# Zero stores and scatters one at a time, and the near bias as one product, in an attention and expert layer

## The edit

The nine zero stores of 512 KB, which ScalarE issued one after the other before its first item, become items of the list: three after the drain of v0, and one after the gate product of each later sequence but the last. The 64 scatters, two a step from step 12 to step 43, become one a step from step 8 to step 71. The six routing pieces go to steps 0 to 5 in place of every second step from 1 to 11. The expert stage starts at step 80 (FFN_AT) in place of 78, and its first loads go to steps 76 and 77. The store of an attention result (ZS) is placed by step, 4 steps after its product was listed. The near bias is added with one product with the whole 128x128 identity for each tile, in place of four with 32-column slices of it.

```diff
--- before.py
+++ after.py
@@ -32,7 +32,7 @@
 JP = JG + 1
 NW = 4
 LV = 3
-FFN_AT, FFN_STEP = 3 * NK + 6, 11
+FFN_AT, FFN_STEP = 3 * NK + 8, 11
 XC_AT, XC_STEP = 12 * NK + 4, 12
 BS = 4
 POOL_SET = 1
@@ -96,19 +96,21 @@
                     its.append(("FL", n + i + NW))
 
     its.extend([("LA", 0), ("LP", 0, 1), ("LB", 0), ("M", "xT0"), ("D", "xT0"), ("GT", 0)])
+    zeros = [("Z", i) for i in range(NZ)]
     both("k0", "ks0")
     its.extend([("SK", 0), ("LA", 1), ("LA", 2), ("LA", 3)])
-    its.extend([("M", "v0"), ("D", "v0")])
+    its.extend([("M", "v0"), ("D", "v0")] + zeros[0:3])
     both("q0", "qs0")
     its.extend([("SQ", 0), ("LP", 1, 4)])
     its.extend([("LA", 4), ("LA", 5), ("LA", 6), ("LA", 7), ("LP", 4, 8)])
     both("qr0", "qr1", "qr2", "qr3")
     its.extend([("SB", 0), ("LS", 0), ("LS", 1), ("LS", 2), ("VZ", 0), ("VZ", 1)])
+    zeros = zeros[3:]
     for c in range(1, B):
-        its.extend([("LB", c), ("M", f"xT{c}"), ("D", f"xT{c}"), ("GT", c)])
+        its.extend([("LB", c), ("M", f"xT{c}"), ("D", f"xT{c}"), ("GT", c)] + zeros[c - 1:c])
         if c == 3:
             its.extend([("LX", 1), ("LS", 3), ("LS", 4), ("LS", 5)])
-    route = {1: 0, 3: 1, 5: 2, 7: 3, 9: 4, 11: 5}
+    route = {i: i for i in range(6)}
     bursts = {}
     for q in range((NBLK + BS - 1) // BS):
         p = FFN_AT + FFN_STEP * q
@@ -160,15 +162,16 @@
             its.extend([("RV", u - 1), ("M", f"rs{u - 1}"), ("D", f"rs{u - 1}")])
         if k == 16 and u and u % 2 == 0:
             side.extend([f"o{u // 2 - 1}"])
+            due.append((p + 4, ("ZS", u // 2 - 1)))
         if p in route:
             if route[p] == 3:
                 both("tot0")
             its.append(("RT", route[p]))
-        if 12 <= p < 44:
-            its.append(("SC", p - 12))
-        if p == 58:
+        if 8 <= p < 8 + 2 * NT:
+            its.append(("SC", p - 8))
+        if p == FFN_AT - 4:
             its.append(("W2",))
-        if p == 60:
+        if p == FFN_AT - 3:
             its.extend([("FX", 0)] + [("FL", i) for i in range(NW)])
             both("fT0")
             its.append(("FX", 1))
@@ -421,6 +424,10 @@
                     sp.wait_ge(m_filled[n % NM], n // NM + 1)
                     sp.wait_ge(vT_ready, b)
                     sp.dma_start(xnT[:, :], xnT_d[b]).then_inc(xnT_in, 16)
+                elif x_[0] == "ZS":
+                    b = x_[1]
+                    sp.wait_ge(z_ready, b + 1)
+                    sp.dma_start(z_d[b].rearrange("p (t d) -> p t d", t=NI), xb[:, :, :]).then_inc(z_out, 16)
                 elif x_[0] == "W2":
                     sp.wait_ge(scattered, 16 * 2 * NT)
                     sp.wait_ge(m_filled[turns[f"xT{B - 1}"] % NM], turns[f"xT{B - 1}"] // NM + 1)
@@ -428,10 +435,8 @@
                 elif x_[0] == "D":
                     head, n = split(x_[1])
                     if head == "o":
-                        sp.wait_ge(z_ready, n + 1)
-                        if n < B - 1:
-                            sp.dma_start(z_d[n].rearrange("p (t d) -> p t d", t=NI), xb[:, :, :]).then_inc(z_out, 16)
-                        else:
+                        if n == B - 1:
+                            sp.wait_ge(z_ready, B)
                             sp.dma_start(out_v[n], xb[:, :, :]).then_inc(out_done, 16)
                     elif head == "y" and (n % 4 == 3 or n == NBLK - 1):
                         q = n // 4
@@ -539,14 +544,13 @@
                     own = bass.AP(h_.tensor, h_.offset, [[A, 128], [0, 2 * J], [1, A], [0, DH]])
                     nc.gpsimd.tensor_tensor(vz[u % 2][:, :, :, :].rearrange("p j g (a d) -> p (j g) a d", a=A), rows, own, ALU.mult).then_inc(v_ready, 1)
                 elif x_[0] == "SC":
-                    t = x_[1]
-                    if t == 0:
+                    t, k = divmod(x_[1], 2)
+                    if x_[1] == 0:
                         pool.wait_ge(routed, 1)
                         pool.wait_ge(xn_ready, B)
                         pool.wait_ge(zeroed, 16 * NZ)
-                    for k in range(2):
-                        nc.gpsimd.indirect_dma_start(out=xg_d, out_offset=bass.IndirectOffsetOnAxis(ap=slot_i[:, k, t:t + 1], axis=0),
-                                                     in_=xn_all[:, t, :], in_offset=None).then_inc(scattered, 16)
+                    nc.gpsimd.indirect_dma_start(out=xg_d, out_offset=bass.IndirectOffsetOnAxis(ap=slot_i[:, k, t:t + 1], axis=0),
+                                                 in_=xn_all[:, t, :], in_offset=None).then_inc(scattered, 16)
                 elif x_[0] == "FL":
                     blk = x_[1]
                     if blk == 0:
@@ -567,12 +571,13 @@
         @block.scalar
         def _(act):
             act.wait_ge(consts, 16 * len(loads))
-            act.wait_ge(zero_ready, 1)
-            for i in range(NZ):
-                nc.scalar.dma_start(xg_d.rearrange("(p r) d -> p (r d)", p=128)[:, 1024 * i:1024 * i + 1024],
-                                    band[:, :, :].rearrange("p r g -> p (r g)")).then_inc(zeroed, 16)
             for x_ in items:
-                if x_[0] == "D":
+                if x_[0] == "Z":
+                    i = x_[1]
+                    act.wait_ge(zero_ready, 1)
+                    nc.scalar.dma_start(xg_d.rearrange("(p r) d -> p (r d)", p=128)[:, 1024 * i:1024 * i + 1024],
+                                        band[:, :, :].rearrange("p r g -> p (r g)")).then_inc(zeroed, 16)
+                elif x_[0] == "D":
                     name = x_[1]
                     head, n = split(name)
                     m = bank(name)
@@ -965,10 +970,8 @@
                 w = min(n, WIN)
                 b_ = bias_s[u % 2][:, :, :]
                 near = bass.AP(b_.tensor, b_.offset + (WIN - w) * JP + 2 * j + gs_[0], [[WIN * JP, 128]] + ([[1, 2]] if two else []) + [[JP, w]])
-                for a in range(A):
-                    dst = m[C * a:C * a + C, :]
-                    dst = dst.rearrange("p (g n) -> p g n", g=2)[:, :, n - w:n] if two else dst[:, n - w:n]
-                    last = mm(dst, id_s[:, C * a:C * a + C], near, start=False, stop=True, skip_group_check=True)
+                dst = m[:, :].rearrange("p (g n) -> p g n", g=2)[:, :, n - w:n] if two else m[:, n - w:n]
+                last = mm(dst, id_s[:, :], near, start=False, stop=True, skip_group_check=True)
                 last.then_inc(s_filled, 1)
 
             def values(u, Q):
```

## The computation

```python
def reference(x, w_q, w_k, w_v, w_o, rel_emb, Wg, W1, b1, W2, b2):
    xn = _layernorm(x, axis=-1)
    # attention
    q, k, v = shape(xn @ w_q.T), shape(xn @ w_k.T), shape(xn @ w_v.T)
    q, k = rotary(q) / sqrt(8), rotary(k)
    rel = rel_emb[jnp.clip(pos[None, :] - pos[:, None], -32, 32) + 32]
    scores = einsum('bhqd,bhkd->bhqk', q, k) + einsum('bhqd,qkd->bhqk', q, rel)
    attn = softmax(where(causal, scores, -1e18), axis=-1)
    ctx = einsum('bhqk,bhkd->bhqd', attn, v) + einsum('bhqk,qkd->bhqd', attn, rel)
    att = ctx.transpose(0, 2, 1, 3).reshape(B, L, 128) @ w_o.T
    # experts, the two best of 8
    P = softmax(xn @ Wg)
    P_norm = P * mask_top2 / ((P * mask_top2).sum(-1, keepdims=True) + 1e-9)
    h = gelu(einsum('bsd,edf->ebsf', xn, W1) + b1, approximate=False)
    y = einsum('ebsd,bse->bsd', einsum('ebsf,efd->ebsd', h, W2) + b2, P_norm)
    return x + att + y
```

## Baseline

| | |
|---|---|
| median time | 869.46 us |
| profiled execution, its own time | 861.41 us |
| its span | 859.6 us |
| mean granted PE clock | 0.875 |
| PE busy | 612.1 us (71%) |
| PE weight loads | 447.2 us (52%) |
| VectorE busy | 523.6 us (61%) |
| ScalarE busy | 444.0 us (52%) |
| GpSimd busy | 324.8 us (38%) |
| DMA | 143.62 MB, mean 167 GB/s |

### One profiled run, no edit

How to read it: one execution, slowest core, us unless ns; L and a number is a source line. 1 busy time by engine, 2 the same in 40 slices (tenths; PEclk the granted TensorE clock), 3 DMA queues, 4 the chain that set the end, 5 groups by cost and what they waited for, 6 DMA issues and landing times. The chain is left out here.

```text
span 859.6 us, 25574 instructions
## 1 busy us (share of the span) xinstructions
PE 612.1 (71%) x10380; PEld 447.2 (52%) x10380; DVE 523.6 (61%) x1199; ACT 444.0 (52%) x1410; POOL 324.8 (38%) x311
## 2 busy tenths in 40 slices
PE   0467585802887878888885887878888887677763
PEld 0354363401665657765664655766557655444442
DVE  1454977703766555666643666456575777789982
ACT  0122264501677667766564665666657655455550
POOL 1450387776221261214411125321250416636430
PEclk9866688955999999999898999999999888879876
DMA  7687129736579576776746867768574777778822
GB/s 264 257 200 192 44 82 209 184 106 201 130 196 199 141 185 154 220 177 166 170 132 153 163 154 154 200 185 189 152 187 123 186 143 182 207 176 206 192 70 54
DMA packets 206533, 143.62 MB, mean 167 GB/s; under 512 B 142992, under 2 KB 181008, under 8 KB 204112
## 3 DMA queue, kind: packets, MB, share of 16 engines
q1 hardware_dynamic: 194336, 103.62, 50.4%
q0 software_dynamic: 9776, 31.81, 13.4%
q10 hardware_dynamic: 2304, 6.55, 2.2%
HBM read 90.82 MB, written 53.28 MB: 168 GB/s over the span
## 5 line engine op out<-in xcount | busy, mean ns | idle before, releaser
L637 ACT ACTIVATE P<-S,nmax 128x160 f32<-128x160 f32 (+15 forms) x512 | 246.6, 487 | 281.5 <-DVE nmax L768 189.1
L963 PE MATMUL S<-kst,qst 72*32 72x32 bf16 (+15 forms) x2048 | 148.1, 307 | 115.8 <-ACT P L637 110.7
L789 DVE STREAM_TRANSPOSE PT<-P 128x320 f32<-128x320 f32 (+11 forms) x384 | 207.0, 539 | 13.0 <-ACT P L637 10.7
L971 PE MATMUL S<-bias_s,id_s 128*32 128x64 f32 (+1 forms) x3072 | 194.0, 327 | 2.0 <-issue 1.9
L768 DVE TENSOR_REDUCE nmax<-S 128x1 f32<-128x288 f32 (+7 forms) x256 | 139.9, 546 | 51.5 <-PE S L971 49.2
L963 PEld LDWEIGHTS S<-kst,qst 72*32 72x32 bf16 x2048 | 57.6, 102 | 209.1 <-ACT P L637 170.2
L555 POOL DMA_INDIRECT ffn<-in_w1x,widx x71 | 67.6, 952 | 248.8 <-DVE ffn L848 241.7
L971 PEld LDWEIGHTS S<-bias_s,id_s 128*32 128x32 f32 x3072 | 106.7, 120 | 13.7 <-issue 3.7
L616 ACT ACTIVATE ffn<-M,ffn 128x128 f32<-128x128 f32 x284 | 81.2, 369 | 45.6 <-PE M L944 41.9
L637 ACT ACTIVATION_READ_ACCUMULATOR P<-S,nmax 128x1 f32 x512 | 100.7, 197 | 0.0
L944 PE MATMUL M<-w_s,ffn 128*128 x568 | 80.0, 292 | 28.0 <-ACTq L619 27.7
(11 more groups left out here) (122 smaller groups left out, 612.0 us busy)
## 6 DMA issues: line engine op xcount, KB each, us to landing
bias_s<-bias_d SPq DMA_DIRECT2D x64, 264.0 KB
near_d<-P SPq DMA_DIRECT2D x128, 128.0 KB
qst<-part_q SPq DMA_DIRECT2D x48, 192.0 KB
kst<-part_k SPq DMA_DIRECT2D x48, 192.0 KB
bias_d<-qr_s SPq DMA_DIRECT2D x16, 528.0 KB
band<-near_d SPq DMA_DIRECT2D x64, 128.0 KB
xg_d<-band ACTq DMA_DIRECT2D x9, 512.0 KB, 8.7
ffn<-xg_d SPq DMA_DIRECT2D x18, 256.0 KB, 6.4
```

What stands on the lines that cost most here:

```text
L637: ins = nc.scalar.activation(P[Q % 2][:, base:base + n], S[s % NS][:, 256 * o:256 * o + n], ACT.Exp, bias=nmax[:, s % NS, g:g + 1], accum_ ...
L789: nc.vector.transpose(dst, src).then_inc(t_done, 1)
L963: mm(m[C * a:C * a + C, 256 * o:256 * o + n], qst[i][0:KS, 2 * a + g, C * j:C * j + C], kst[i][0:KS, 2 * a + g, 0:n], start=(o == 0), stop ...
L971: last = mm(dst, id_s[:, C * a:C * a + C], near, start=False, stop=True, skip_group_check=True)
```

## Forecast, written ahead of the run

The prediction took the in-order loop of products, maximum, exp and transpose as the bound, no single engine, PE busiest (612.1 of 859.6 us). Sum: 869.5 - 8 - 22 - 28 = 811 us, 8 times in 10 within 780 to 838.

## Timing with the edit

The kernel now needs 3.1% more time.

The changed kernel takes 894.0 us, the kernel before 868.83 us in the same comparison: a ratio of 1.0311, 95% interval 1.0252 to 1.037. It is 25 us slower, where 811 us had been forecast.

The account below looks back on a forecast made before the run.

Parts of the forecast that it names:

- what one whole product costs: Near bias: one whole product is two records at 0.13 us each, saving 0.10 us per one-head tile, 0.20 per two-head tile.
- the term of -28 us: Near bias as one whole product: 51 us of PE order saved over 256 one-head and 128 two-head tiles, 28 us off.
- The strongest way to slower: Whole-identity loads add 0.2 us a tile, scatters push the expert stage back: about 885 us; slower was given 0.03.
- a later expert stage: Scatters, now ending with the expert stage's start, push it back; part of the about 885 us case, no size of its own.
- the start: Kernel start: with ScalarE's zero stores behind it, the xnT copy comes about 10 us earlier; 8 us off.
- the wait behind the scatters: Step 55's vz product, behind 64 GpSimd scatters: VectorE's 27.23 us wait shrinks to about 5 us; 22 us off.
- The clock: Whole kernel: part of the gain could come back as a lower granted clock, since the PE gets idler; no size given.

## Looking back

### Why the prediction was wrong

**The main cause.** One bias product with the whole identity is dearer here than four with slices of it. With the slices put back and all else of the change kept, the kernel took 849.81 us, not 894.0; with the whole product alone in the kernel before it took 920.89 us, where that kernel has 870.83. At a granted clock of 1.00 a one-head tile of 320 keys takes TensorE 0.66 us with the whole product and 0.38 us with slices. The price is in the weight loads and the wait ahead of them: one more whole product on only two columns, behind the four slices, made a tile take 0.80 us for 0.38 and the kernel 60.5 us longer, and the same product with a 32-column slice left the tile as it was and made the kernel 6 us longer.

**The failed step: what one whole product costs.** The prediction took 0.13 us for a whole record from the expert stage's products, where eight come in 1.06 us, and concluded that two would undercut eight sliced records that block 0.22 us; it took 28 us off for it. Its own rows don't give that: two records at 0.13 us are 0.26 us, more than 0.22, and the 0.10 us saved on a tile came from no row. That row shows whole products that follow each other, on adjacent columns. In a tile the whole product stands between sliced score products, and from its load to the next tile's takes 0.41 us (291.00 to 291.41 us in the trace after), with 0.14 us of idle ahead of the load. The trace of the kernel with the extra whole product shows 0.22 us of idle before its load and the next tile's score products starting 0.31 us after it; there too the sliced loads follow the score products' loads within 0.01 us. The slices overlap each other and the score products, eight records of 0.43 us within 0.22 us of a tile; of the whole product's record of 0.48 us only 0.14 lie beside them. So the term of -28 us was in truth +44 us (894.0 - 849.81).

The page TensorEngine Tiling (Array Packing) of the Trainium skill, section Key Properties, says that a change of tiling mode drains TensorE, and that different tiles can load weights and multiply in parallel. With that the trace agrees: 0.22 us of idle before a whole load behind sliced products, 0.01 us between sliced loads. No run here tells a drain from a whole load that waits until the slices' products are through. The page TensorE: Matmul & The Clock Gate of the Trainium skill, section LDWEIGHTS (loading the stationary operand), puts a load at the number of columns divided by 1.2, in ns, which makes a difference of 80 ns between 128 and 32 columns as an estimate; the shortest load records of the bias products here are 186 ns whole and 106 ns sliced, the same difference. Each is 79 ns longer than the page's figure, and here the measurement decides.

**The stride was left out, and isn't shown to matter.** The bias columns are 33 floats apart. With adjacent columns of another tile in their place, which leaves bias and mask out of the scores, the sliced tile of 384 keys fell from 0.40 to 0.29 us, the whole one from 0.68 to 0.64, and the kernels went from 849.81 to 847.87 us and from 894.0 to 883.04. In a two-head tile of 160 keys the fall was 0.60 to 0.37 us in slices and 0.89 to 0.67 whole. So the stride costs the slices no less than the whole product, and the price of whole over sliced is there without it: 0.30 to 0.35 us a tile, 35 us in the kernel. The 9 us by which that is less than 44 lie within what the intervals of the four times leave open. The page SBUF — State Buffer of the Trainium skill, section Door 1: The DMA port swizzle (why `[64,N]` ≈ `[32,N]`), tells of 16-byte lines and a penalty for each access that crosses to a new line; that adjacent columns save 0.04 to 0.23 us a tile agrees with a price of that kind, though no run here tried a step other than 33 floats and 1.

**The strongest way to slower was named and given 3 in 100.** It said that whole loads can't slip in beside the score products and would add 0.2 us to a tile, and put the kernel at 885 us. Measured are 0.28 us a tile and 894 us. Its mechanism was right on the bias; its second half, a later expert stage, showed as a wait 8.5 us longer, though by the place of the loads in the list and not by the scatters themselves. Of the 0.28 us on each of 384 tiles, 108 us in TensorE's order, 44 us reached the end. With one more whole product a tile, 0.42 us and 161 us in TensorE's order, 60.5 us did: 41 and 38 of 100. The trace before already had a row for it. Where a whole projection product follows sliced bias products, its load stands idle for the same 0.22 us, at a granted clock of 1.00:

```profile
304.37 0.27 PEld L971 LDWEIGHTS S<-bias_s,id_s 128*32 128x32 f32 x8
304.86 0.30 PEld L926 LDWEIGHTS M<-xnT,wqs_s 128*128 128x128 f32 x2 [0.22 <-issue]
```

With 0.30 us for the load itself that is 0.52 us for a whole product behind slices, against 0.22 for the slices. The prediction read a row without sliced neighbours, and so gave 3 in 100 to what this row makes the likely outcome.

**The start and the scatters: both waits fell as forecast, the kernel gained less.** The prediction took 8 us for the start and 22 us for the wait behind the scatters. The first score product came at 63.57 us in place of 73.3 with the slices back, 9.7 us earlier, and VectorE's wait for vz fell from 27.2 to 2.0 us. But the kernel gained 21 us of the 30 forecast (849.81 against 870.83). 8.5 us went into the wait for the expert stage's first tokens, 18.71 us for 10.18. The change lists their loads 17 and 18 steps later, so that in SyncE's queue they come behind other stores and loads and are issued at 211.80 us for 205.39, 13 us after the last scatter (198.34 us). The prediction had left that wait out of the sum. In the changed kernel it is 14.12 us. The start and the wait together are 35 us shorter; after the 21 gained and the 8.5, some 5 us aren't traced.

**The clock.** The prediction warned that an idler TensorE could get a lower clock. It got a lower one, 0.807 for 0.875, but while it was busier, 84% for 71%; with the slices back the clock was 0.867. How much of the 44 us is the clock's isn't settled. A low clock makes whole products dearer still: the two-head tile of 160 keys takes 0.89 us whole and 0.60 in slices at a granted clock of 1.00, and 1.13 (617.64 to 618.77 in the changed kernel) and 0.71 (593.50 to 594.21 with the slices put back) at 0.50. But the kernel with the extra whole load lost 60 us at a clock of 0.85, and by much the same share of what its tiles grew, so a loss of that size needs no clock as low as 0.807. The start of VectorE's last operation on each attention unit's row sums shows when the loss comes (us, in the three traces):

| unit | 0 | 1 | 2 | 5 | 8 | 12 | 15 |
|---|---|---|---|---|---|---|---|
| before | 131.08 | 166.16 | 242.99 | 396.70 | 577.10 | 744.79 | 847.68 |
| slices put back | 123.64 | 159.81 | 224.48 | 387.44 | 552.66 | 731.31 | 835.08 |
| changed | 130.16 | 166.66 | 227.25 | 399.33 | 575.07 | 766.38 | 877.07 |

The changed kernel is 6.5 us behind the one with slices after the first unit, 2.8 after the third, as the wait for the expert stage swallows some, and then falls behind to 42 us, by 2 to 4 us a unit, in the expert stage and after it. These are single executions; the last column has the slices 12.6 us ahead of before, where the medians have 21.

### What to carry to other kernels

The price of a matmul is that of its place: read it from a row in which the same kinds of products are its neighbours, and count the time from one start to the next rather than records. Where the neighbours work on slices of the array, as the score products do here, keep a small product sliced too, even if that makes four instructions of one. When work is spread to remove a wait, follow what has to be listed behind its last piece: here the scatters' end moved back by 4 us, the loads behind them by 17 steps of the list, and the next stage's wait grew by 8.5 us.

### What the runs showed of the hardware that was not expected

A product on two columns made a 0.38 us tile 0.42 us longer when it was whole, and the kernel 60.5 us; with 32 columns of weights it left the tile as it was and cost the kernel 6 us. At a granted clock of 1.00 two whole float32 load records take 0.30 us together, eight sliced ones 0.22 to 0.33.

A float32 moving operand with a step of 33 elements made the sliced tile 0.11 us longer than adjacent elements (0.40 for 0.29 us), yet in slices that moved the kernel's time by no more than the intervals (0.979 and 0.9779). Why the shorter tiles don't show isn't settled: the mean granted clock was lower too, 0.83 for 0.867, and at a granted clock of 0.50 a two-head tile of 160 keys takes 0.67 us with adjacent elements and 0.71 with the step, where it is 0.37 and 0.60 at 1.00.

The mean granted clock was lower in the kernels whose bias product is whole (0.807, 0.782, and 0.803 with adjacent columns) than in those with slices (0.875, 0.867, 0.89, 0.83); the one with slices and the extra whole load had 0.85.
